# A two-layer token tower on one core: the first attention's end reordered, idle TensorE products resized through routing and heads, norms shared anew

### What does this kernel compute?

```python
h = tokenizer(x)                                   # (4, 256, 192)
# 1. spiking attention: q, k, v are 0/1 spikes
q, k, v = (branch(layernorm(h), i) for i in range(3))   # branch: x @ W, batch norm, threshold
xa = lif((q @ k.T * scale) @ v, 0.5)               # counted spikes, thresholded
h = h + branch(xa, 3)                              # product with W3, batch norm folded in, >= threshold
# 2. eight experts, one for each token
n = layernorm(h)
p = softmax(n @ Ws + bs); e = argmax(p)
h = h + (gelu(n @ W1[e] + b1[e]) @ W2[e] + b2[e]) * max(p)
# 3. gated attention with a decay over positions, then the projection Wo and a norm
n = layernorm(h)
o = ((silu(n @ Wq) @ silu(n @ Wk).T) * decay) @ silu(n @ Wv)
h = h + layernorm((o * sigmoid(n @ Wg1 @ Wg2)) @ Wo) * ln_w + ln_b
# 4. eight experts, two for each token
n = layernorm(h)
p = softmax(n @ Wr.T); top2 = top_k(p, 2)
balance = 1 + 0.1 * (p.sum(0) - 1) + 0.01
w = p[top2] / balance[top2]; w = w / w.sum()
h = h + sum(w * (silu(n @ w1[e]) @ w2[e] for e in top2))
```

### What does the change do?

`y3` gets four PSUM banks of its own (1, 0, 7, 6), so that all four products run ahead of the first pair's transposes; the spikes of pair 1 are made on VectorE in one step instead of two on ScalarE. The transposes of pairs move to banks 4 and 5. VectorE normalises both halves of pairs 2 and 3, tile 0 of the second attention's input, and the last tile of its output, all of which were (wholly or in half) GpSimd's. f32 `keep_warm` products go; counted bf16 fillers stand before, inside and after the routing's products and ahead of the first tile of each expert block. In `route` the one-hot rows (`ohr`) come ahead of the table of experts (`texp`). In `mlp` the transposes of tile 1 move into the products of tile 0. The weights of the second routing are split: probabilities and their sum come before the expert block, the rest behind the copies of its first two tiles.

```diff
+Y3_BANKS = (1, 0, 7, 6)
...
             def y3(b):
 
-                pe.wait_ge(s_ready, b + 1)
+                if b == 1:
+                    pe.wait_ge(s_second, 1)
+                else:
+                    pe.wait_ge(s_ready, b + 1 if b == 0 else b)
                 if b >= 2:
-                    pe.wait_ge(fire_done, b - 1)
+                    pe.wait_ge(xt_ready, T)
...
-            y3(0)
             xa(2)
+            y3(0)
             pe.wait_ge(qT_ready, T)
-            y3(1)
             xa(3)
-            filler(4, 3)
-            pair_transposed(0)
+            y3(1)
             y3(2)
-            filler(3, 3)
+            y3(3)
+            pair_transposed(0)
+            filler(2, 3)
             pair_transposed(1)
             pair_logits(0)
-            y3(3)
-            filler(2, 3)
-            pair_transposed(2)
+            filler(4, 3)
             pair_logits(1)
-            filler(2, 3)
+            pair_transposed(2)
+            filler(3, 3)
             pair_logits(2)
             pair_transposed(3)
+            filler(2, 3)
             pair_logits(3).then_inc(logit_done, 1)
...
             def route(k):
 
+                filler((4, 10)[k], 7)
                 pe.wait_ge(oh_ready, k + 1)
...
                 last.then_inc(rank_done, 1)
+                filler(16, 7)
...
                 last.then_inc(inv_done, 1)
-                if k == 1:
+                if k == 0:
+                    filler(18, 7)
+                else:
+                    filler(8, 7)
                     pe.wait_ge(imp_ready, 1)
                     mm(bank(5, P, E), ones[:], rt[:, 0, 0, :]).then_inc(imp_done, 1)
+                    filler(6, 7)
...
                     for f in range(C // 2):
+                        if inserted and f == 1:
+                            rows(*inserted)
+                            xt(inserted[0])
...
-                keep_warm(2, 3)
                 pe.wait_ge(texp_ready, k + 1)
 
                 rows(0, 0)
                 xt(0)
-                up(0, 0, 0, False, (1, 0))
-                xt(1)
+                filler(4, 7)
                 pe.wait_ge(map_ready, 2 * k + 2)
+                if k == 1:
+                    pe.wait_ge(imp_read, 1)
+                up(0, 0, 0, False, None, (1, 0))
...
-            keep_warm(10, SC_BANK)
-            pe.wait_ge(back[0][0], 16)
-            keep_warm(2, SC_BANK)
-            pe.wait_ge(var_ready[2], 1)
-            keep_warm(1, SC_BANK)
+            filler(33, SC_BANK)
             transposed(0)
...
+            pe.wait_ge(pt_ready, 2 * T)
             out_projected(T - 1)
             transposed(T + 2)
+            filler(2, SC_BANK + 3)
             pe.wait_ge(attn_out, T)
             logits(T - 2)
+            filler(6, SC_BANK + 3)
             transposed(T + 3)
...
             kv_copy(HALF - 1)
+            dve.wait_ge(xa_done, 2)
+            v.tensor_scalar(s16[0:DH, 1].rearrange("p h c n -> p (h c n)"), bank(3, DH), 1.0, None, ALU.is_ge
+                            ).then_inc(s_second, 1)
             fire(0)
...
-            for t in range(3):
-                input_sum(t)
+            input_sum(0)
+            input_sum(1)
+            normalise(2, 0, 1)
+            input_sum(2)
...
             next_stats(T - 1)
+            dve.wait_ge(xn_last, T - 1)
+            normalise(4, T - 1, T, sig=xn_last)
 
             route(1)
-            weights(1)
+            probabilities(1)
             mlp(1)
```

More of the change, by code:

```diff
@@ L392, in build @@
         s_ready = sem("s_ready")
+        s_second = sem("s_second")
         short_ready = sem("short_ready")
@@ L405, in build @@
         imp_done = sem("imp_done")
+        imp_read = sem("imp_read")
         ohr_ready = sem("ohr_ready")
@@ L614, in _ @@
                                         ).then_inc(rstd_ready[1], 1)
-                if b < HALF - 1:
+                if b < HALF - 2:
                     pool.wait_ge(rstd_ready[1], b + 1)
@@ L624, in norm_in, with residual @@
                 root(2, t, 1, t + 1)
-                pool.wait_ge(rstd_ready[2], t + 1)
-                nc.gpsimd.tensor_scalar(xn[:, t, :], H[:, t, :], mv[:, 2, t, 0:1], rstd[:, 2, t:t + 1],
-                                        ALU.subtract, ALU.mult).then_inc(xn_ready, 1)
+                if t >= 1:
+                    pool.wait_ge(rstd_ready[2], t + 1)
+                    pool.wait_ge(xn_ready, T + HALF + t)
+                    nc.gpsimd.tensor_scalar(xn[:, t, :], H[:, t, :], mv[:, 2, t, 0:1], rstd[:, 2, t:t + 1],
+                                            ALU.subtract, ALU.mult).then_inc(xn_ready, 1)
+            def residual(t):
                 pool.wait_ge(xn_ready, T + HALF + t + 1)
@@ L633, in norm_out @@
                 root(4, t, 1, t + 1)
+                if t == T - 1:
+                    return
                 pool.wait_ge(rstd_ready[4], t + 1)
@@ L643, in queries_decayed @@
                 nc.gpsimd.tensor_tensor(qd, qf, decT, ALU.mult).then_inc(qd_ready, 1)
-            for t in range(3):
-                norm_in(t)
+            norm_in(0)
+            norm_in(1)
+            residual(0)
+            residual(1)
+            norm_in(2)
+            residual(2)
             for t in range(T + 1):
@@ L653, in _ @@
                     norm_in(t + 3)
+                    residual(t + 3)
                 if t >= 1:
@@ L700, in _ @@
             last.then_inc(pe_t, 1)
-            def keep_warm(n, bk):
-                for _ in range(n):
-                    mm(bank(bk), ident, cst[:, 0:512])
             def level0_transposed(part, bk):
@@ L864, in y3 @@
                             r = DH + 1 - c
-                            last = mm(bank(7 - b % 2, P, D, h * D), s16[0:r, b % 2, h, c, :], w3s[0:r, part, c, :],
+                            last = mm(bank(Y3_BANKS[b], P, D, h * D), s16[0:r, b % 2, h, c, :], w3s[0:r, part, c, :],
                                       part == 0 and c == 0, part == 2 and c == 1)
@@ L869, in pair_transposed @@
             def pair_transposed(b):
+                pe.wait_ge(s_ready, HALF - 1)
                 pe.wait_ge(xn_ready, T + b + 1)
@@ L876, in pair_transposed @@
                     for c in range(2):
-                        last = tr(bank(b % 2, DH, P, (2 * h + c) * P), xn[:, b + h * HALF, c * DH:(c + 1) * DH], ident)
+                        last = tr(bank(4 + b % 2, DH, P, (2 * h + c) * P), xn[:, b + h * HALF, c * DH:(c + 1) * DH], ident)
                 last.then_inc(pe_xt, 1)
@@ L887, in _ @@
             pe.wait_ge(rw_in, 64)
+            pe.wait_ge(bnw_ready, 3)
             pe.wait_ge(kv_ready, HALF)
-            pe.wait_ge(bnw_ready, 3)
+            xa(2)
             y3(0)
-            xa(2)
             pe.wait_ge(qT_ready, T)
+            xa(3)
             y3(1)
-            xa(3)
-            filler(4, 3)
+            y3(2)
+            y3(3)
             pair_transposed(0)
-            y3(2)
-            filler(3, 3)
+            filler(2, 3)
             pair_transposed(1)
             pair_logits(0)
-            y3(3)
-            filler(2, 3)
+            filler(4, 3)
+            pair_logits(1)
             pair_transposed(2)
-            pair_logits(1)
-            filler(2, 3)
+            filler(3, 3)
             pair_logits(2)
             pair_transposed(3)
+            filler(2, 3)
             pair_logits(3).then_inc(logit_done, 1)
             def route(k):
+                filler((4, 10)[k], 7)
                 pe.wait_ge(oh_ready, k + 1)
@@ L948, in xt, with up @@
                     last.then_inc(m["xt"], 1)
-                def up(s, b, quarter, prior, following=None):
+                def up(s, b, quarter, prior, following=None, inserted=None):
                     pe.wait_ge(m["xgT"], s + 1)
@@ L1253, in spikes_out @@
                 act.wait_ge(xa_done, b + 1)
-                act.activation(short[:, b % 2, :], bank(2 + b, DH), ACT.Relu, scale=-1.0, bias=cst[0:DH, C_COUNT:C_COUNT + 1]
+                act.activation(short[:, b // 2 if b < 3 else 0, :], bank(2 + b, DH), ACT.Relu, scale=-1.0, bias=cst[0:DH, C_COUNT:C_COUNT + 1]
                                ).then_inc(short_ready, 1)
-                act.wait_ge(short_ready, b + 1)
+                act.wait_ge(short_ready, b + 1 if b == 0 else b)
                 if b >= 2:
                     act.wait_ge(y3_done, b - 1)
-                act.activation(s16[0:DH, b % 2].rearrange("p h c n -> p (h c n)"), short[:, b % 2, :], ACT.Relu, scale=-1.0,
+                act.activation(s16[0:DH, b % 2].rearrange("p h c n -> p (h c n)"), short[:, b // 2 if b < 3 else 0, :], ACT.Relu, scale=-1.0,
                                bias=cst[0:DH, C_COUNT + 1:C_COUNT + 2]).then_inc(s_ready, 1)
@@ L1265, in pair_copy @@
                 act.activation(xT[:].rearrange("p (h b) c n -> p h b (c n)", b=HALF)[:, :, b],
-                               bank(b % 2, DH).rearrange("p (h n) -> p h n", h=2), ACT.Copy).then_inc(pair_copied, 1)
```

(44 more changed lines are left out.)

### What does the profiler show before the change?

The page is one execution under the profiler, slowest core; times in us unless marked ns, Lnnn a source line. Parts: engine busy times, 40 slices in busy tenths (PEclk is TensorE's granted clock), DMA queues, the critical chain, the costliest instruction groups (busy, mean ns, idle before and its releaser), DMA issues.

```text
span 358.0 us, 8734 instructions
## 1 busy us (share of the span) xinstructions
PE 300.9 (84%) x3188; PEld 246.4 (69%) x3188; DVE 186.1 (52%) x565; ACT 134.4 (38%) x295; POOL 141.4 (40%) x163
## 2 busy tenths in 40 slices
PE   8899999766469999998989999997227999999920
PEld 4774567555169999996478887864114999999910
DVE  7962554542723443342327877653484555555516
ACT  4032222613537677674023322230221444445500
POOL 4770010240273445222433655632115566665320
PEclk9999999995589999999999999995557999999985
DMA  7727992011277556400300000000016676777127
GB/s 193 122 93 272 407 363 48 1 55 35 76 241 242 184 178 188 163 24 25 99 3 0 13 13 11 13 25 11 11 44 196 189 216 206 202 189 189 64 70 226
DMA packets 22566, 43.83 MB, mean 122 GB/s; under 512 B 5012, under 2 KB 13384, under 8 KB 22536
## 3 DMA queue, kind: packets, MB, share of 16 engines
q1 hardware_dynamic: 15352, 33.22, 30.1%
q0 software_dynamic: 4256, 7.92, 7.9%
q10 hardware_dynamic: 2928, 2.29, 2.0%
HBM read 37.32 MB, written 6.10 MB: 121 GB/s over the span
## 4 chain that ended last, share of the span: by engine, by line
PE 74%; DVE 11%; DMA 6%; issue 3%; POOL 3%; ACT 1%; ACTq 0%; DVEq 0%; POOLq 0%
PE ps L662 70%; PE ps L665 4%; POOL w_space L562 2%; DMA w2a<-y_rows 2%; DMA w_space<-in_x,idx 1%; DVE ohr L1708 1%; DMA xg<-xn_rows,gid 1%; DMA idx<-in_idx 1%; DVE stats L1604 1%; DMA y_rows<-ys,did 1%; DVE H L1600 1%; ACTq L1410 0%; DVE xn L1543 0%; DVE w_space L1852 0%; POOL rstd L572 0%
## 5 line engine op out<-in xcount | busy, mean ns | idle before, releaser
L662 PE MATMUL ps<-xgT,w_space 64*128 64x128 f32 x1092 | 70.9, 279 | 4.7 <-DVE xgT L1778 2.4
L662 PEld LDWEIGHTS ps<-xgT,w_space 64*128 64x128 f32 x1092 | 66.3, 191 | 7.9 <-issue 3.5
L662 PE MATMUL ps<-w_space,hT 64*128 64x192 f32 x728 | 68.1, 328 | 2.7 <-DVE ys L1793 2.6
L662 PEld LDWEIGHTS ps<-w_space,hT 64*128 64x128 f32 x728 | 59.1, 188 | 3.3 <-issue 3.3
L604 POOL DMA_INDIRECT y_rows<-ys,did x38 | 37.4, 983 | 59.0 <-DVE ys L1793 58.7
L596 POOL DMA_INDIRECT xg<-xn_rows,gid x38 | 36.9, 972 | 47.0 <-DVE did L1728 30.7
L572 POOL TENSOR_TENSOR rstd<-var_eps,mhalf 128x1 f32<-128x1 f32 (+1 forms) x28 | 16.6, 594 | 54.1 <-DVE var_eps L1538 54.1
L1776 DVE COPY xgT<-ps 128x256 f32<-128x256 f32 x38 | 16.1, 425 | 35.2 <-PE ps L665 35.1
L1294 ACT ACTIVATE hT<-ps,b1a 128x128 f32<-128x128 f32 x90 | 24.9, 378 | 11.4 <-PE ps L662 11.4
L1307 ACT ACTIVATE w_space<-w2b 128x768 f32 x23 | 19.4, 844 | 25.4 <-PE ps L662 19.5
L662 PE MATMUL ps<-region 32*128 32x256 f32 (+4 forms) x208 | 22.3, 324 | 2.0 <-DVE ys L1872 0.7
(11 more groups left out here) (205 smaller groups left out, 469.7 us busy)
## 6 DMA issues: line engine op xcount, KB each, us to landing
w_space<-in_w1b SPq DMA_DIRECT2D x23, 384.0 KB, 3.9
w_space<-in_w1a SPq DMA_DIRECT2D x15, 576.0 KB, 3.9
w2a<-in_w2a SPq DMA_DIRECT2D x8, 576.0 KB, 8.0
w2b<-in_w2b SPq DMA_DIRECT2D x8, 384.0 KB, 12.8
xn_rows<-xn SPq DMA_DIRECT2D x16, 96.0 KB, 1.6
region<-bn_rows ACTq DMA_DIRECT2D x2, 384.0 KB
b2a<-in_b2a SPq DMA_DIRECT2D x1, 768.0 KB, 15.8
w2a<-y_rows SPq DMA_DIRECT2D x4, 192.0 KB, 4.6
```

The costliest lines, as they stand in the source:

```text
L662: return nc.tensor.matmul(o, l, r, start=start, stop=stop)
```

### How long did it take before?

| what | value |
| --- | --- |
| median of three runs | 359.19 us |
| the profiled execution, and its span | 359.86 us, 358.0 us |
| busy: TensorE, VectorE, ScalarE, GpSimd | 84%, 52%, 38%, 40% |
| chain that ended last: TensorE, VectorE, DMA | 74%, 11%, 6% |
| end of the first attention and its logits, 66 to 87 us: granted clock until 80 us, from 80 to 90 us | 1.00, 0.55 |
| first routing, 88 to 96 us: TensorE busy, granted clock | 2.95 of 8 us, 0.50 |
| first expert block, 110 to 158 us: one tile of 128 tokens | 4.13 us, clock 1.00 |
| second attention, 190 to 215 us: TensorE busy, granted clock | 25.00 of 25 us, 1.00 |
| its end and the second routing, 244 to 268 us: TensorE busy, granted clock | 8.49 of 24 us, 0.50 |
| second expert block, 280 to 300 us: one tile of 128 tokens | 2.93 us, clock 1.00 |

### Did it help?

The edit saved 4.1% of the run time.

The changed kernel takes 344.44 us, the median of four runs (343.86 to 347.64), beside 360.16 us for the kernel before (four runs, 357.28 to 362.13). The ratio is 0.9588, with a 95% interval of 0.9496 to 0.968. The profiled execution took 343.86 us, its span is 342.0 us.

The account below looks back on a forecast made before the run. The prediction saw no engine at its limit where the change acts, only short chains of waits and TensorE at the 0.50 clock. Four gains sum to 18.5 us, less some 3 for new waits: 343 us, 337 to 351.

Parts of the forecast that it names:

- four terms: Gains at first attention's end 6.5 us, first routing 3.5, second attention's start 3, second routing 5.5; sum 18.5 us.
- new waits: Whole kernel: some 3 us taken off the summed gain of 18.5 us for waits that the change would add.
- The term: End of the first attention: with all products ahead, VectorE's fourth step starts at 74, logits end near 80; gain 6.5 us.
- First routing and first tile: Tile 1's 1.17 us gap goes, tile 0's products take 2.2 us, one-hot rows come 0.8 us earlier; gain 3.5 us.
- Start of the second attention: 33 fillers at 0.26 us end near 177, where f32 products held TensorE until 180.03; gain 3 us.
- Second routing: f32 hold of 1.5 us, 1.17 gap, 0.9 ordering and 0.7 norm go, clock may give 1 to 2; gain 5.5 us.
- The way to the other side: Filler blocks: clock falls anyway, fillers take 0.5 us each and hold TensorE past their chains by some 16 us; 360 us.
- the forecast's bad case: Blocks of 16, 18, 10 and 33 fillers at half clock overrun their chains by some 16 us, eating the gain: 360 us.

### Why the prediction came out right, and where its terms did not

The forecast was 343 us (337 to 351), and the time is 344.44: a gain of 15.7 us. The forecast summed four terms to 18.5 us and took off some 3 for new waits; that leaves 15.5, which from the 359.19 us then known gives 343.7, a little more than the 343 it said. The four terms came out at 6.15, 0.96, 2.82 and 5.95 us in the profiled executions, 15.9 together. The forecast's 3 us for new waits and its one large miss, of 2.5 us, nearly cancel; that part of the hit is luck.

**Main cause.** Of the 16.0 us of span the largest piece, 6.15, is the order of the products at the first attention's end. Before, VectorE's four steps of add and statistics waited for products that stood behind transposes, which in turn waited for VectorE's earlier steps. With all four products ahead, the fourth step follows the first by 5.5 us and not 10.0, and the stretch from the first step to the routing's first product falls from 20.94 to 14.79 us. Of this, 4.51 us lie between the first and the fourth step; the other 1.64 lie behind it, where the clock used to fall before the logits were done (the last pair's took 1.89 us, now 1.07). The kernel before with this part alone had a stretch of 15.02 us and took 355.23 us against 360.20. The changed kernel with the old order put back took 353.95 us, the median without its longest run; there the clock fell among the pairs as well, so it prices more than the order. The term said 6.5 us; 6.15 came.

**Clock or order.** With all idle products at the routings taken out, the changed kernel's mean clock was back at 0.913, as before the change, and it took 347.93 us: three quarters of the gain don't need the clock at the routings. The idle products there are worth about 3 us, and that as long as the clock stays up: 2.8 us in the profiled executions, in the stretches where they stood and right behind. Ahead of the second routing, where the clock fell in four of five executions with them, the stretch took 14.36 to 15.46 us and without them 13.51.

**First routing and first tile: the step that failed.** The forecast added up three savings: 1.17 us for a gap before tile 1's products, 1.4 for tile 0's products at the full clock and 0.8 for the earlier one-hot rows, some 3.5 in all. The trace gives 0.96. What failed is the overlap: the sum took the gap and tile 0's slow products as gained in full, while beside them runs a load that the forecast left out. Tile 1's weights are loaded only once tile 0's gathered rows have landed, before and after the change; the rows landed at 93.40 us and the weights released the products at 99.21, 5.81 us later. Before, this was 6.61 us (99.09 to 105.70), so whatever was saved in between, only 0.80 us came of it. Ahead of the landing the gather started 0.60 us earlier, counted from the routing's first product, but took 3.96 us and not 3.53, likely because it now starts together with the load of tile 0's weights; 0.16 us were left. With the transposes put back behind tile 0's products nothing was lost in either block (16.10 against 16.35 us, and 16.82 against 16.77, from the routing's first product to tile 1's). Loading tile 1's weights earlier did not lift the cap: the gather went from 3.96 to 5.03 us, and tile 0's products were done later. The 3 us that the forecast took off for new waits covered this miss; they were not derived from it.

**Start of the second attention.** The forecast was 3 us, because f32 products nobody reads held TensorE until 180.03 us while the norm was done at 177.16. The stretch fell by 2.82 us. The 33 bf16 products that replace them take 7.30 us, 0.22 each and not the 0.26 assumed, and end 1.1 us before the norm is done. No run undoes this part alone; it rests on these rows and on the run with the order alone, where this stretch stayed at 15.07 us (15.08 before).

**Second routing.** The forecast was 5.5 us. From the last tile's scores to tile 1's products it fell from 35.60 to 29.65 us, 5.95. But 2.1 of them hang on the clock: the same kernel, profiled again, lost the clock in this place and needed 14.95 us and not 12.88 up to the routing. No run splits the rest. Of the terms, the f32 products that held the first transposes are gone: these now wait 0.94 us for their rows. The norm's way from the start of the root to the transposes is 1.19 us instead of 1.81. With the one-hot rows ahead the gather starts 9.06 us after the routing's first product instead of 9.75. The gap before tile 1's products gave nothing by itself, again because of the weights.

**The way to the other side**, which the forecast named as the strongest, was idle products at half clock that hold TensorE past the chains they cover. It exists. With the old order of products put back, the clock fell among the pairs, and logits, idle products and the routing's counting products, which number the tokens, ran as one piece of 9.19 us on the chain. In both profiled executions of the changed kernel the clock held at the first routing; where it fell ahead of the second the loss there was 2.1 us, far from the 16 us of the forecast's bad case.

### What carries over to other kernels?

Before pricing a gap on TensorE, ask what else releases the next products: here a load issued behind another transfer had only 0.8 us of slack and took most of three savings. Ask too what a reordered chain now starts at the same time: the gather that came to start with a load took 0.43 us longer. When two engines hand work back and forth in pairs, put all products that need nothing from the other engine ahead of those that do, which by itself was worth 5 us here. Count the time of idle products at half clock too, where it doubles: where they ended 0.3 to 1.6 us early at the full clock they cost nothing, and where the clock fell all the same they became the chain. A run without them tells whether they pay, stage by stage: here they did at the first routing, and ahead of the second mostly not.

### What did the runs show that was not expected?

- The clock falls in the same code in one execution and not in another: the changed kernel had mean clocks of 0.958 to 0.985 over eight runs, with times from 342.60 to 347.64 us. In six profiled executions of the changed kernel and its variants it fell five times ahead of the second routing and three times at the second attention's start. The code of these stretches is the same in all six, but for the idle products that one lacks ahead of the second routing. In the kernel before it fell near 81 us though no wait of TensorE between 69 and 81 us was over 1.64 us. What decides it stays open.
- One more weight load in flight made the gather of 128 rows take 5.03 us and not 3.96, and the second block's 3.97 and not 3.30.
- An idle bf16 product of 512 columns takes 0.22 us at the full clock (33 in 7.30) and 0.44 at half (10 in 4.43).
